# Second block's attention: the projections of the next pair of heads in quarters, one in each step

### What does this kernel compute?

```python
def _L1_attn_ref(x, W_qkv, scale, W_out, b_out):
    qkv = x @ W_qkv
    q, k, v = (to_heads(t) for t in jnp.split(qkv, 3, axis=-1))
    dots = jnp.einsum('bhid,bhjd->bhij', q, k) * scale[None, :, None, None]
    dots = jnp.where(eye(n), -jnp.inf, dots)
    scores = jax.nn.softmax(dots, axis=-1)
    out = jnp.einsum('bhij,bhjd->bhid', scores, v)
    return out.transpose(0, 2, 1, 3).reshape(b, n, h * d) @ W_out + b_out
```

### What was edited?

In each of the first 20 steps TensorE makes one quarter of what the next pair of heads needs: the queries, the keys, or the values of one half of the tokens. The order within a step becomes score, value product, quarter, transposes, so a step has four PSUM units. The values are two units; VectorE copies the first and ScalarE the second. For the first pair, queries and keys of the first half of the tokens are still made ahead of the turned second half, the values wholly behind it.

```diff
+def next_pair(s):
+    hp, r = divmod(s, GB)
+    return (("Q1", hp + 1), ("K1", hp + 1), ("V1", hp + 1, 0), ("V1", hp + 1, 1))[r]
...
+    u += [("Q1", 0), ("K1", 0), ("V1", 0, 0), ("V1", 0, 1)]
     for s in range(STEPS + 3):
-        if s % 4 == 0 and s < STEPS:
-            u += [("Q1", s // 4), ("K1", s // 4), ("V1", s // 4)]
         if s < STEPS:
             u.append(("S1", s))
+        if s >= 3:
+            u.append(("O1", s - 3))
+        if s < STEPS - GB:
+            u.append(next_pair(s))
         if 2 <= s < STEPS + 2:
             u.append(("T1", s - 2))
-        if s >= 3:
-            u.append(("O1", s - 3))
```

ScalarE:

```diff
+                keys1(0)
+                values1(0)
                 for s in range(STEPS + 3):
-                    if s % 4 == 0 and s < STEPS:
-                        hp = s // 4
-                        copy(("K1", hp), k1[hp % 2].rearrange("p (c n) -> p c n", c=2), c288(("K1", hp), 128))
                     if s < STEPS:
                         exp_pair(g, act, s)
-                    if 2 <= s < STEPS + 2 and s % 2 == 0:
-                        copy(("T1", s - 2), pt1[s % 2].rearrange("p a b n -> p a (b n)"), c288(("T1", s - 2), T72))
                     if s >= 3 and s % 2 == 1:
                         hp, b = divmod(s - 3, 4)
                         copy(("O1", s - 3), ot1[:, hp, b * TOK:(b + 1) * TOK], slot(("O1", s - 3))[:, 0, 0:TOK])
+                    if s < STEPS - GB and s % GB == 1:
+                        keys1(s // GB + 1)
+                    if s < STEPS - GB and s % GB == 3:
+                        values1(s // GB + 1)
+                    if 2 <= s < STEPS + 2 and s % 2 == 0:
+                        copy(("T1", s - 2), pt1[s % 2].rearrange("p a b n -> p a (b n)"), c288(("T1", s - 2), T72))
```

TensorE:

```diff
+                turned = begin(("LN", 2, 1))
+                slots = [begin((name, 0), [("LN", 2, 0)]) for name in ("Q1", "K1")]
+                for name, s in zip(("Q1", "K1"), slots):
+                    project1(name, 0, s, 0)
+                pe.wait_ge(ln_ready, g * 12 + 6)
+                turn_tile(turned, 1, tm_z)
+                emptied(pe, g, ("LN", 2, 1))
+                for name, s in zip(("Q1", "K1"), slots):
+                    project1(name, 0, s, 1)
+                for c in range(2):
+                    values1(0, c, begin(("V1", 0, c)))
                 for s_ in range(STEPS + 3):
-                    if s_ % 4 == 0 and s_ < STEPS:
...
                     if s_ < STEPS:
                         score_pair(s_)
+                    if s_ >= 3:
+                        hp, b = divmod(s_ - 3, 4)
+                        attend(("O1", s_ - 3), pt1[(s_ - 3) % 2], lambda t, a_: v1[hp % 2][:, t, a_, :], b,
+                               [("T1", s_ - 3)] + both("V1", hp))
+                    if s_ < STEPS - GB:
+                        name, hp, *c = next_pair(s_)
+                        s = begin((name, hp, *c))
+                        if name == "V1":
+                            values1(hp, c[0], s)
+                        else:
+                            for c in range(2):
+                                project1(name, hp, s, c)
                     if 2 <= s_ < STEPS + 2:
                         pe.wait_ge(probs_ready[1], g * STEPS + (s_ - 1))
                         turn_probs(("T1", s_ - 2), p12[(s_ - 2) % 3])
-                    if s_ >= 3:
-                        hp, b = divmod(s_ - 3, 4)
-                        attend(("O1", s_ - 3), pt1[(s_ - 3) % 2], lambda t, a_: v1[hp % 2][:, t, a_, :], b,
-                               [("T1", s_ - 3), ("V1", hp)])
```

More of the change, by code:

```diff
@@ L724, in _, with keys1, values1 @@
                 chunk(("LN", 2, 1), 1)
+                def keys1(hp):
+                    copy(("K1", hp), k1[hp % 2].rearrange("p (c n) -> p c n", c=2), c288(("K1", hp), 128))
+                def values1(hp):
+                    copy(("V1", hp, 1), v1[hp % 2][:, 4:8],
+                         slot(("V1", hp, 1))[0:T72, 0, :].rearrange("p (j a d) -> p j a d", j=4, a=2))
+                keys1(0)
+                values1(0)
                 for s in range(STEPS + 3):
-                    if s % 4 == 0 and s < STEPS:
-                        hp = s // 4
-                        copy(("K1", hp), k1[hp % 2].rearrange("p (c n) -> p c n", c=2), c288(("K1", hp), 128))
                     if s < STEPS:
                         exp_pair(g, act, s)
-                    if 2 <= s < STEPS + 2 and s % 2 == 0:
-                        copy(("T1", s - 2), pt1[s % 2].rearrange("p a b n -> p a (b n)"), c288(("T1", s - 2), T72))
                     if s >= 3 and s % 2 == 1:
@@ L1036, in max_pair, with queries1, values1 @@
                                             AX.X, ALU.max, negate=True).then_inc(max_ready[1], 1)
-                for s in range(STEPS + 3):
[L1039 to L1048, removed]
+                def queries1(hp):
+                    filled(dve, g, ("Q1", hp))
+                    nc.vector.tensor_scalar(q1[hp % 2].rearrange("p (c n) -> p c n", c=2), c288(("Q1", hp), 128),
+                                            scale1[:, hp:hp + 1], None, ALU.mult).then_inc(to_empty(("Q1", hp)), 1)
+                def values1(hp):
+                    copy(("V1", hp, 0), v1[hp % 2][:, 0:4],
+                         slot(("V1", hp, 0))[0:T72, 0, :].rearrange("p (j a d) -> p j a d", j=4, a=2))
+                queries1(0)
+                values1(0)
+                for s in range(STEPS + 3):
                     if s < STEPS:
@@ L1057, in _ @@
                                                 ALU.mult).then_inc(probs_ready[1], 1)
-                    if 2 <= s < STEPS + 2 and s % 2 == 1:
-                        copy(("T1", s - 2), pt1[s % 2].rearrange("p a b n -> p a (b n)"), c288(("T1", s - 2), T72))
                     if s >= 3 and s % 2 == 0:
@@ L1062, in _ @@
                         copy(("O1", s - 3), ot1[:, hp, b * TOK:(b + 1) * TOK], slot(("O1", s - 3))[:, 0, 0:TOK])
+                    if s < STEPS - GB and s % GB == 0:
+                        queries1(s // GB + 1)
+                    if s < STEPS - GB and s % GB == 2:
+                        values1(s // GB + 1)
+                    if 2 <= s < STEPS + 2 and s % 2 == 1:
+                        copy(("T1", s - 2), pt1[s % 2].rearrange("p a b n -> p a (b n)"), c288(("T1", s - 2), T72))
                 dve.wait_ge(bias1_added, g + 1)
@@ L1428, in _, with values1 @@
                 pe.wait_ge(w_l1, 80)
+                def values1(hp, c, s):
+                    cols = slice(hp * 128, (hp + 1) * 128)
+                    for t in range(4):
+                        at = (4 * c + t) * T72
+                        for hf in range(2):
+                            ins = nc.tensor.matmul(s[0:T72, 0, t * 128:(t + 1) * 128],
+                                                   fm_x[:, hf, at:at + T72], qkv1_w[:, hf, 2, cols],
+                                                   start=(hf == 0), stop=(hf == 1))
+                    ins.then_inc(psum_filled, 1)
@@ L1430, in project1 @@
                 def project1(name, hp, s, c):
                     cols = slice(hp * 128, (hp + 1) * 128)
[L1433 to L1442, removed]
+                    for hf in range(2):
+                        ins = nc.tensor.matmul(s[0:128, c, 0:CH], qkv1_w[:, hf, 0 if name == "Q1" else 1, cols],
+                                               fm_x[:, hf, c * CH:(c + 1) * CH], start=(hf == 0), stop=(hf == 1))
@@ L1443, in project1 @@
                     if c == 1:
                         ins.then_inc(psum_filled, 1)
-                for s_ in range(STEPS + 3):
-                    if s_ % 4 == 0 and s_ < STEPS:
[L1448 to L1465, removed]
+                turned = begin(("LN", 2, 1))
```

### What did one profiled run look like?

The page is one execution under the profiler, slowest core; times in us unless marked ns, Lnnn a source line. Parts: engine busy times, 40 slices in busy tenths (PEclk is TensorE's granted clock), DMA queues, the critical chain, the costliest instruction groups (busy, mean ns, idle before and its releaser), DMA issues.

```text
span 8103.0 us, 169953 instructions
## 1 busy us (share of the span) xinstructions
PE 6518.8 (80%) x66768; PEld 5673.1 (70%) x66768; DVE 3714.9 (46%) x8985; ACT 2472.4 (31%) x8912; POOL 1630.2 (20%) x1850
## 2 busy tenths in 40 slices
PE   6788887878878787887878878788787887878878
PEld 5677676776767677776767767777677676776767
DVE  3353553535435354353643535445354453544535
ACT  2132332324323142231422314224142241422413
POOL 3112121121212212022130211203112031121311
PEclk8788888888888898887988878899798897888978
DMA  4000000000000000000000000000000000000000
GB/s 108 21 8 16 7 9 20 8 18 4 8 21 8 21 1 11 18 8 21 2 18 11 8 21 2 18 11 8 21 1 19 10 8 21 1 21 8 8 21 3
DMA packets 118089, 117.27 MB, mean 14 GB/s; under 512 B 47292, under 2 KB 106530, under 8 KB 117132
## 3 DMA queue, kind: packets, MB, share of 16 engines
q1 hardware_dynamic: 99676, 61.22, 2.9%
q0 software_dynamic: 16016, 43.50, 1.9%
q10 hardware_dynamic: 1536, 0.79, 0.0%
HBM read 57.83 MB, written 40.82 MB: 12 GB/s over the span
## 4 chain that ended last, share of the span: by engine, by line
PE 46%; issue 36%; POOL 6%; DVE 6%; ACT 3%; DMA 2%; SPq 0%; DVEq 0%; POOLq 0%; ACTq 0%
PE ps L1214 7%; PE ps L1277 6%; PE ps L1365 6%; PE ps L1225 6%; PE ps L1302 5%; PE ps L1383 5%; PE ps L1249 3%; PE ps L1234 2%; POOL arena L646 2%; POOL expert_rows L638 2%; ACT arena L390 2%; PE ps L1194 1%; POOL rstd L591 1%; DVE arena L381 1%; PE ps L1272 1%
## 5 line engine op out<-in xcount | busy, mean ns | idle before, releaser
L694 ACT COPY arena<-ps 72x576 f32<-72x576 f32 (+5 forms) x624 | 336.3, 539 | 2462.2 <-PE ps L1194 1399.1
L390 ACT ACTIVATE arena<-ps,negmax 108x144 f32<-108x144 f32 x2048 | 750.9, 382 | 601.5 <-DVE negmax L934 601.5
L877 DVE COPY arena<-ps 72x576 f32<-72x576 f32 (+4 forms) x736 | 430.2, 585 | 914.2 <-PE ps L1383 327.3
L1194 PE MATMUL ps<-ident,arena 96*96 96x96 f32 x1344 | 215.9, 319 | 734.1 <-DVE arena L862 604.9
L591 POOL TENSOR_TENSOR rstd<-var_eps,minus_half 96x3 f32<-96x3 f32 x192 | 168.9, 880 | 2916.0 <-DVE var_eps L855 2875.7
L398 ACT ACTIVATE arena<-ps,negmax 72x144 f32<-72x144 f32 x1536 | 560.6, 376 | 535.6 <-DVE negmax L1034 534.7
L1194 PEld LDWEIGHTS ps<-ident,arena 96*96 96x96 f32 x1344 | 163.4, 165 | 788.2 <-DVE arena L862 463.7
L613 POOL TENSOR_TENSOR arena<-arena,mix_in 96x432 f32<-96x432 f32 x512 | 568.3, 1133 | 521.6 <-PE ps L1277 297.1
L1249 PE MATMUL ps<-arena 72*32 72x72 f32 x18432 | 506.7, 244 | 75.4 <-DVE arena L877 34.6
L1277 PE MATMUL ps<-arena 97*108 97x144 f32 (+1 forms) x4096 | 544.1, 285 | 14.5 <-ACT arena L694 14.5
L1249 PEld LDWEIGHTS ps<-arena 72*32 72x32 f32 x18432 | 447.7, 120 | 134.7 <-DVE arena L877 48.3
(11 more groups left out here) (225 smaller groups left out, 12164.4 us busy)
## 6 DMA issues: line engine op xcount, KB each, us to landing
arena<-expert_rows SPq DMA_DIRECT2D x48, 360.0 KB, 5.1
result_rows<-arena SPq DMA_DIRECT2D x128, 96.0 KB
h<-arena SPq DMA_DIRECT2D x16, 432.0 KB, 3.9
out<-h SPq DMA_DIRECT2D x16, 432.0 KB, 3.6
result_rows<-arena SPq DMA_DIRECT2D x256, 19.5 KB
moe_wi<-in_moe_wi POOLq DMA_DIRECT2D x8, 576.0 KB, 15.3
moe_wo<-in_moe_wo POOLq DMA_DIRECT2D x8, 576.0 KB, 16.7
arena<-in_x SPq DMA_DIRECT2D x32, 96.0 KB, 3.0
```

Of the source, the lines that this page charges most:

```text
L390: ins = nc.scalar.activation(probs0[t % 3][0:RP, i, :], s[0:RP, i // 2, (i % 2) * TOK:(i % 2 + 1) * TOK], ACT.Exp, bias=negmax[t % 3][:, i ...
L877: nc.vector.tensor_copy(out_, in_).then_inc(to_empty(key_), 1)
L1194: ins = nc.tensor.transpose(s[0:HT, hf, (j % HALF) * HT:(j % HALF + 1) * HT], src[:, j, hf * HT:(hf + 1) * HT], ident[0:HT, 0:HT])
```

### How long did it take before?

| what | before |
|---|---|
| time, median of 3 runs | 8117.06 us (8109.08 to 8117.98) |
| the profiled execution | 8104.77 us, its span 8103.0 us |
| mean granted TensorE clock | 0.859 |
| TensorE matmul busy | 6518.8 us (80%) |
| VectorE busy | 3714.9 us (46%) |
| ScalarE busy | 2472.4 us (31%) |
| transposes of the probabilities (L1412), count | 3072, median 226 ns |

### Faster or slower?

The kernel needs nearly the same time, 0.43% less.

| | before | after |
|---|---|---|
| time, median | 8113.43 us (6 runs, 8106.18 to 8132.61) | 8080.2 us (6 runs, 8069.19 to 8089.59) |
| ratio | | 0.9957, 95% interval 0.9943 to 0.9971 |
| the profiled execution, its span | 8104.77, 8103.0 us | 8069.19, 8067.4 us |
| mean granted TensorE clock | 0.859 | 0.854 |

The kernel is 33 us faster, and its mean clock is a little lower. From the page after: busy time by engine, and the granted clock in 40 slices.

The account below looks back on a forecast made before the run. The prediction took TensorE to bound the second block's attention. Per group 6.2 us saved less 3 given back, net 3.2 us, x 16 = 51 us, shaded to 45, gave 8072 us, range 8030 to 8122.

Parts of the forecast that it names:

- The waits: Second block's attention, TensorE ahead of the transposes: 8.2 us lost in each of 16 groups, about 2 left, 6.2 saved.
- the allowance for the start: Each group's start: 1.8 us of values behind the second half's wait, more unit changes, clock low longer; 3 us given back.
- shading for denser work: Whole kernel: the gain of 51 us cut to 45, since denser work may get a lower clock.
- The last steps: Last pair of heads, without quarters: about 2 us of waits left a group; transposes' copy (0.75 us) fits, nothing added.
- The sum: All 16 groups: net 3.2 us each, 51 us together, shaded to 45.

### Why was the prediction close: two misses that cancelled?

The forecast was 8072 us and the kernel took 8080.2. That the two lie so near is luck. The main cause of the gain of 33 us is that TensorE no longer waits in the first 20 steps of each group and so keeps its full clock there: these steps fall from 90.80 us in the mean to 77.45, and that in each of the 16 groups. Most of the 13.4 us is lost again on both sides of them (5.1 + 6.0 + 0.8 us), by two other parts of the same diff.

- **The waits.** The forecast left 6.2 us of waiting a group to be saved. TensorE's idle time in these steps fell by 7.2 us a group, from 7.41 to 0.21. Near, and the argument was right: a score that must wait for the exponentials of the step before needs 3.16 us, a step now takes 3.87 (77.45 / 20), and TensorE is busy for 77.24 of 77.45 us.
- **The term that was left out.** "Saved: 6.2 us" counted the waits alone. They could be followed by a stretch at 1.2 GHz, and these cost up to another 7.25 us a group. (7.2 and 7.25 are 1.1 us more than the 13.35 gained. Work at 1.2 GHz took less than twice as long, so 7.25 is a little too much, and small pieces bring more changes of unit; how the 1.1 us divides stays open.) The forecast used the clock only against the change: in the allowance for the start, and by shading for denser work. The runs show the reverse: in the kernel without the two side effects told below the clock stayed full for 112.6 us on end in half of the groups, and with a single wait of 1.9 us put into each group that kernel went from 7881.8 to 8408.4 us.
- **The start.** The values of the first pair now come behind the normalised second half. The forecast took 3 us for this, for a clock that stays low longer and for more changes of unit; from the transposes of that half to the first score it costs 5.1 us, of which 3.84 are clock. TensorE idles 1.90 us ahead of these transposes, where it had been making values, and the clock, low since an idle of 20 us ahead of the stage, comes back 5.6 to 8.9 us behind their start, instead of 1.3 to 1.5 us ahead of it. With the values of the first half put back ahead, this stretch was 5.29 us again, against 5.28 before, and the kernel took 8014.2 us. Right mechanism, and too small a size.
- **The last steps.** "The copy of the transposes (0.75 us) just fits behind a score, so I add nothing for it." This holds while a quarter lengthens the step. In the last pair of heads (step 20 to the last value product) there is none, the copying engine is still at the exponentials, and the value product waits 0.7 to 1.2 us for its copy. With the clock that falls there it costs 6.0 us a group. With the old order in these steps alone the kernel took 7988.2 us.
- **The sum.** 13.4 us saved instead of 6.2, and about 11 given back instead of 3: net 2.3 us a group instead of 3.2, which the forecast then shaded from 51 us in all to 45. The total was near for the wrong reasons.
- **Not the order.** The new order of score, value product and transposes, with the projections left in bursts, took 8563.7 us against 8121.0. Alone it costs 443 us. Whether the quarters need it in the first 20 steps is not shown: quarters with the old order there were not tried.

What the change was worth without its two side effects is shown: with the values of the first half ahead and the old order in the last steps the kernel took 7881.8 us, 2.8% less than before (ratio 0.9719, 0.9695 to 0.9743).

The Trainium skill (TensorE: Matmul & The Clock Gate, section A second HAM failure mode: psum-queue depth-cycling) tells of a kernel in which small idle gaps between groups of matmuls made the clock swing between its two levels. This case agrees: waits of 0.8 to 2.4 us sufficed, and what they cost in clock was about as much as TensorE's idle time in the first 20 steps before (7.25 against 7.4 us a group), and far more with the new order alone (29.1 against 8.7). The same page, section Loop structure matters more than you think, has copies by another engine leave the clock alone as long as the matmuls follow at once; the first 20 steps after agree, at 77.24 us busy of 77.45 and a clock of 1.00.

### What carries over to other kernels?

Where TensorE bounds a stage, cost a wait by what the granted clock does behind it, read for that stretch, and not by its own length: here 7.2 us of idle time went, and 13.35 us of the stage with it. When small pieces are spread over a loop, look at the iterations that get no piece, and at the work that used to bridge a wait ahead of the loop; both kept their old length only when they kept their old order. A total that comes out near the forecast proves nothing of its terms, so compare stretch by stretch.

### What did the runs show of the hardware?

- One wait of 1.9 us in each group, in a stage that had run at full clock, brought it to 1.2 GHz for 48 to 96 us in 15 of 16 groups, with TensorE busy 99.38 of 101.39 us in the first of them. The Trainium skill (TensorE: Matmul & The Clock Gate, section What's actually happening) has full speed return soon once the engine is busy; here it did not, and the measurement decides.
- What the engine does while low may matter for the return. In the kernel before and in the one with only the order changed, each of the 105 returns within the steps fell into the bursts of query and key projections, and the other 23 of the stage into the output projection. With quarters and one added wait, the clock returned only in the output projection in 9 of the 16 groups. But it can return without a burst: in the other 7 it did so five times in a quarter of queries or keys and twice in transposes, and with four added waits a group 20 of the 31 returns within the steps fell into transposes. Whether the burst helps was not tried by itself, and stays open.
- The same wait may bring a fall or not. In the kernel before, waits of 0.72 and 0.44 us in a pair of heads left the clock at 1.00. A wait of 0.81 us stands at the same place in all 16 groups: in nine the clock fell within 1.4 us of its end, in seven it stayed full. In the kernel without the two side effects the waits of the last pair of heads up to such a fall are alike in all groups too, none over 0.37 us, and the clock fell there in eight of the 16.
